# Sliding attention in blocks of 32 queries by 64 keys instead of 64 by 128

## The chip, the cores and the metric

The kernel runs on one core of a Trainium2 chip. The metric is the device time of one execution in microseconds (us); the profile calls the first to the last instruction the span.

## The reference

The kernel computes two layers of a network on 4 sequences of 1024 tokens of 128 channels, in float32. The first layer holds a two-deep block of local attention with a feed-forward part (added by half), and then the part that is changed here, a causal attention with a sliding window:

```python
H, D, window_size = (16, 64, 32)
xn = rms_norm(x)
q, k, v = jnp.split(xn @ w_qkv.T, 3, axis=-1)      # 16 heads of 64 each
q, k = apply_rope(q, cos, sin), apply_rope(k, cos, sin)
attn = jnp.einsum('bhqd,bhkd->bhqk', q, k) / math.sqrt(D)
mask = (q_pos >= k_pos) & (q_pos - k_pos <= window_size)
attn = softmax(where(mask, attn, -1e9))
out = jnp.einsum('bhqk,bhkd->bhqd', attn, v)
return out.transpose(0, 2, 1, 3).reshape(B, T, H * D) @ w_out.T
```

So a query sees itself and the 32 keys before it. After it come a mixture of experts, a linear attention and a second mixture; none of them is touched.

## The kernel before

The kernel is one program of stages that follow each other, each a block with a hand-written list of instructions per engine. The function `sliding_attention` (line 683) is one of them. Its unit `u` is one tile of 128 tokens and one half of the 16 heads, 8 heads; there are 32 tiles and so 64 units. The work of a unit is spread over several turns of a loop that every engine runs in its own fixed order, and semaphores (`after(engine, name, u)`) tie the engines together. In turn `i` TensorE does, in this order: the values of unit i-1 (`values`), masks and scores of unit i (`scores`), the transposes of the output of i-1 (`o_turn`), in every second turn a transpose of the input (`h_turn`), the projections to V and to Q and K of unit i+2 (`v_mm`, `qk_mm`), the output projection of i-1 (`y_mm`), the transposes of the probabilities P of unit i (`p0_turn`, `p1_turn`), and the transposes of K and Q of unit i+1 (`qk_turn`).

ScalarE copies what TensorE left in PSUM (K and Q turned, `kT_copy` and `qT_copy`; the input, `h_copy`; the output turned, `oT_copy`; V, `v_copy`; P turned, `pT_copy`) and computes the exponentials (`exps`, four instructions for each of two banks). VectorE normalises the output of i-1 (`reciprocals`, `normalise`), finds the maxima of the scores of i (`neg_max`), adds the output projection to X (`residual`) and does the two multiplications of the rotary embedding of i+2 (`rotary`); GpSimd adds their results.

Queries are taken in two blocks of 64 rows (`BQ`) per tile, each against the 128 keys of its own block and of the one before. K is kept transposed in a ring, so the keys of a block are one slice. The eight heads are four pairs `s` with two members `q`: member q of a pair lies on rows 64q of the array and writes bank q. The scores of a pair of heads and two blocks are four tiles of 64x64 of the array:

```python
last = nc.tensor.matmul(psS[r:r + BQ, q, s * P:(s + 1) * P], qT[z:z + HD, s, r:r + BQ],
                        kRs[z:z + HD, u % 2, s, k0 + r:k0 + r + P], ..., tile_position=(z, r))
```

The mask is a matmul with an identity that writes 0 or -1e30 before the scores are added. P (128 queries by 128 keys of a head) is transposed per head; values then multiply P by V over 128 keys, 64 queries at a time, two tiles of 128x64 of the array. V has a 65th column of ones per head that gives the sum of P. The second block finds its 128 keys in the rows of `V`; the first needs 64 keys of the tile before, and for it SyncE copies V into `VA`, shifted by 64 rows, with two DMAs per unit (lines 961, 962), each issued after V's copy and after the DMAs of the unit before have landed. `V` and `VA` have four places (`VRING`).

Of the kernel before, what the change touches and what calls it, by code (L numbers as in the profile page):

```python
# [12 lines left out]
ALU = mybir.AluOpType  # L13
# [8 lines left out]
P = 128  # L22
# [6 lines left out]
BQ = 64  # L29
HG = 8  # L30
# [49 lines left out]
def bass_macaron(nc, x_in, wqkv, qsc, ksc, wo, lng, lnb, w1, b1, w2, awqkv, awout,  # L80
# [4 lines left out]
    with ctx:  # L85
# [162 lines left out]
        def fb(name, shape, dt=F32):  # L248
# [36 lines left out]
        masks = fb("masks", [P, 2, P], BF16)  # L285
# [6 lines left out]
            "q_sum", "q_done", "k_rot", "k_done", "va")}  # L292
# [389 lines left out]

        def sliding_attention():
# [3 lines left out]
            for name in ("q_mm", "v_mm", "q_turn", "k_turn", "scores", "p0_turn", "p1_turn", "values", "o_turn", "y_mm",  # L687
                         "qT", "kT", "exp0", "exp1", "pT0", "pT1", "v", "oT", "q_cos", "q_sin", "max0", "max1", "rec",
                         "osb", "res", "q_done", "va"):
                n_w[name] += units  # L690
# [8 lines left out]
            def landed(u):  # L699
                return 32 * (base["va"] + u + 1)  # L700
# [15 lines left out]
            with nc.Block() as block:  # L716
                @block.tensor
                def _(pe):
# [25 lines left out]
                    def scores(u):  # L744
                        after(pe, "qT", u)
                        after(pe, "kT", u)
                        k0 = P * (u // 2 % KRING)
                        for q in range(2):
                            for blk in range(2):
                                r, z = blk * BQ, q * HD  # L750
                                first = 1 if u // 2 % TPB == 0 and blk == 0 else 0
                                nc.tensor.matmul(psS[r:r + BQ, q, :].rearrange("p (s n) -> p s n", n=P), idb[z:z + HD, z:z + HD],
                                                 masks[z:z + HD, first, :].unsqueeze(1).to_broadcast([HD, 4, P]),
                                                 start=True, stop=False, skip_group_check=True, tile_position=(z, r))
                        for s in range(4):
                            for q in range(2):
                                for blk in range(2):
                                    r, z = blk * BQ, q * HD
                                    last = nc.tensor.matmul(psS[r:r + BQ, q, s * P:(s + 1) * P], qT[z:z + HD, s, r:r + BQ],
                                                            kRs[z:z + HD, u % 2, s, k0 + r:k0 + r + P], start=False, stop=True,  # L760
# [3 lines left out]
                    def p0_turn(u):  # L764
                        after(pe, "exp0", u)
                        after_tile(pe, "h_act", (u + 3) // 2)
                        for s in range(4):
                            last = nc.tensor.transpose(psP[:, 0, s * P:(s + 1) * P], prob[:, 0, s, :], idt[:])
                        last.then_inc(W["p0_turn"], 1)

                    def p1_turn(u):
                        after(pe, "exp1", u)
                        after(pe, "oT", u - 1)
                        for s in range(4):
                            last = nc.tensor.transpose(psP[:, 1, s * P:(s + 1) * P], prob[:, 1, s, :], idt[:])
                        last.then_inc(W["p1_turn"], 1)

                    def values(u):
                        after(pe, "pT0", u)
                        after(pe, "pT1", u)  # L780
                        after(pe, "v", u)
                        pe.wait_ge(W["va"], landed(u))
                        after(pe, "res", u - 1)
                        for q in range(2):
                            for s in range(4):
                                for blk in range(2):
                                    r = blk * BQ
                                    v = V if blk else VA
                                    last = nc.tensor.matmul(psPO[r:r + BQ, 1 + q, s * (HD + 1):(s + 1) * (HD + 1)],
                                                            probT[:, q, s, r:r + BQ], v[:, u % VRING, 2 * s + q, :],  # L790
                                                            start=True, stop=True, tile_position=(0, r))
# [1200 lines left out]
```

## Time and profile before

| what | before |
|---|---|
| median of 3 runs | 3169.61 us (3166.34 to 3174.91) |
| the profiled execution | 3165.83 us, span 3163.8 us |
| TensorE busy (matmuls) | 2506.5 us, 79% of the span, 24614 matmuls |
| TensorE busy (weight loads) | 1841.1 us, 58% |
| VectorE, ScalarE, GpSimd busy | 1965.9, 1512.6, 1282.7 us |
| hardware DMA queue | 65536 packets, 82.88 MB, 10.4% of 16 engines |

The busy time is a sum over stages with different limits. What the change is worth is to be read from the stage that it edits, some 530 us of the span, and within it from one turn of its loop. Matmuls overlap in the array, so their busy time is not a sum of their durations.

### The profile page before, as it was taken

To read this page: it belongs to the slowest core of one execution; us is meant where nothing else is said; L and a number is where in the kernel's file an instruction comes from. 1 tells how busy PE (TensorE), PEld (TensorE's weight loads), DVE (VectorE), ACT (ScalarE), POOL (GpSimd) and SP (SyncE) were. 2 spreads that over 40 slices of the span, in tenths; PEclk is the share of its full clock that TensorE was granted. 3 is DMA by queue.
4 is the path that set the end of the run, shared out by engine and by line. 5 is a ranking of instruction groups with operands and counts; after the bars stand their busy time and mean duration, and the time that the engine had idled before them with its cause. 6 is when DMAs were issued, how large, how long until landed. Compare 5 with 4: busy or idle time off the path is not lost. (4 is left out here: it accounts for less than half of the span.)

```text
span 3163.8 us, 71405 instructions
## 1 busy us (share of the span) xinstructions
PE 2506.5 (79%) x24614; PEld 1841.1 (58%) x24614; DVE 1965.9 (62%) x4436; ACT 1512.6 (48%) x4166; POOL 1282.7 (41%) x1350
## 2 busy tenths in 40 slices
PE   3999689996699999969996899967326379993274
PEld 2777567775477777746774777746214256662042
DVE  5787458774555555557884478744584178874851
ACT  3888448883366666647885388843101021111001
POOL 2777037770033233227772177720004634430036
PEclk9999899998899999989998999978557789995568
DMA  2111101111011111111111011101201300001012
GB/s 76 32 36 32 38 15 35 33 36 41 9 34 36 35 32 36 36 52 32 34 34 44 8 33 36 32 11 43 62 0 24 57 1 0 0 0 53 0 18 35
DMA packets 77088, 95.07 MB, mean 30 GB/s; under 512 B 12928, under 2 KB 46848, under 8 KB 76032
## 3 DMA queue, kind: packets, MB, share of 16 engines
q1 hardware_dynamic: 65536, 82.88, 10.4%
q0 software_dynamic: 11264, 8.40, 1.9%
q8 instruction: 175, 2.87, 0.4%
q14 instruction: 113, 0.93, 0.1%
HBM read 27.54 MB, written 12.58 MB: 13 GB/s over the span
## 5 line engine op out<-in xcount | busy, mean ns | idle before, releaser
L635 POOL TENSOR_TENSOR t<-t 128x256 f32<-128x256 f32 x256 | 180.7, 727 | 416.4 <-DVE t L546 416.4
L950 POOL TENSOR_TENSOR qk<-t 128x512 f32<-128x512 f32 x128 | 162.1, 1288 | 402.3 <-issue 347.5
L649 POOL TENSOR_TENSOR t<-qn,comb 128x512 f32<-128x512 f32 x256 | 321.7, 1280 | 0.0
L503 ACT ACTIVATE prob<-psS,negmax 128x128 f32<-128x128 f32 x1024 | 278.7, 392 | 0.2
L555 DVE COPY kRs<-psS 128x512 f32<-128x512 f32 x128 | 88.5, 691 | 213.0 <-PE psS L361 213.0
L1341 POOL TENSOR_TENSOR lqm<-lqk,rowm 128x512 f32<-128x512 f32 x128 | 129.4, 1041 | 190.3 <-DVE lqk L1397 148.7
L1753 POOL DMA_INDIRECT xg<-yd,idx x64 | 62.1, 970 | 322.3 <-SPq L1746 303.4
L546 DVE TENSOR_TENSOR t<-psF,comb 128x512 f32<-128x512 f32 x256 | 173.7, 679 | 19.6 <-PE psF L338 12.9
L635 POOL TENSOR_TENSOR qk<-t 128x256 f32<-128x256 f32 x256 | 183.3, 740 | 0.0
L563 DVE TENSOR_REDUCE ss<-sq 128x8 f32<-128x512 f32 x256 | 172.7, 675 | 9.5 <-ACT sq L463 9.5
L510 ACT COPY probT<-psPO 128x512 f32<-128x512 f32 x256 | 148.7, 582 | 62.1 <-PE psPO L390 61.0
L426 PEld LDWEIGHTS psPO<-WO,oT 128*128 128x128 f32 x1024 | 124.8, 192 | 85.6 <-ACT oT L497 85.6
L1028 POOL COPY ybuf<-H 128x256 f32 (+1 forms) x64 | 25.4, 400 | 366.9 <-PE psPO L1040 188.5
L463 ACT ACTIVATE sq<-psF 128x512 f32<-128x512 f32 x256 | 154.4, 606 | 27.7 <-PE psF L343 23.4
L591 DVE TENSOR_REDUCE negmax<-psS 128x4 f32<-128x512 f32 x256 | 164.5, 683 | 3.6 <-PE psS L380 2.6
L902 DVE TENSOR_TENSOR t<-psF,comb 128x1024 f32<-128x1024 f32 x128 | 150.2, 1215 | 13.3 <-PE psF L728 10.6
L426 PE MATMUL psPO<-WO,oT 128*128 128x128 f32 x1024 | 146.6, 287 | 8.1 <-ACT oT L497 8.1
L1735 ACT ACTIVATE esl<-ssl 128x32 f32<-128x32 f32 x2 | 0.5, 229 | 317.9 <-DVE ssl L1723 317.9
L338 PE MATMUL psF<-WA,hB 128*128 128x512 f32 x256 | 139.0, 626 | 16.8 <-DVE t L546 12.1
L411 PE MATMUL psPO<-VA,probT 128*64 128x65 f32 x2048 | 146.3, 224 | 5.7 <-issue 5.7
L411 PE MATMUL psPO<-V,probT 128*64 128x65 f32 x2048 | 146.7, 225 | 0.0
L1600 PE MATMUL psS<-ge,onesb 128*128 128x256 bf16 x102 | 36.2, 395 | 138.9 <-DVE ge L1565 138.9
(289 smaller groups left out, 7175.3 us busy)
## 6 DMA issues: line engine op xcount, KB each, us to landing
VA<-V SPq DMA_DIRECT2D x384, 130.0 KB, 2.4
comb<-in_rope_a SPq DMA_DIRECT2D x4, 1024.0 KB, 6.4
yd<-Z SPq DMA_DIRECT2D x2, 2048.0 KB, 8.8
WA<-in_wqkv SPq DMA_DIRECT2D x4, 768.0 KB, 4.3
E<-in_ew SPq DMA_DIRECT2D x2, 1024.0 KB, 7.1
acc<-X SPq DMA_DIRECT2D x1, 2048.0 KB, 16.4
out_x<-X SPq DMA_DIRECT2D x1, 2048.0 KB, 15.6
W<-in_w SPq DMA_DIRECT2D x4, 384.0 KB, 6.4
```

Of the source, the lines that this page charges most:

```text
L411: last = nc.tensor.matmul(psPO[r:r + BQ, 1 + q, s * (HD + 1):(s + 1) * (HD + 1)], probT[:, q, s, r:r + BQ], v[:, u % VRING, 2 * s + q, :], ...
L426: last = nc.tensor.matmul(psO[:, 260:260 + C], oT[:, c, :], WO[:, c, :], start=(c == 0), stop=(c == 3))
L463: nc.scalar.activation(sq[:, a * GW:(a + 1) * GW], psF[:, a, :], ACT.Square).then_inc(W[x + "_sq"], 1)
L503: last = nc.scalar.activation(prob[:, q, s, :], psS[:, q, s * P:(s + 1) * P], ACT.Exp, bias=negmax[:, q, s:s + 1])
L510: nc.scalar.copy(probT[:, q].rearrange("p s n -> p (s n)"), psP[:, q, :]).then_inc(W[f"pT{q}"], 1)
L546: nc.vector.tensor_tensor(out[:, 0], psF[:, 0, :].rearrange("p (h d) -> p h d", d=HD), comb[:, u % TPB, x, 0].unsqueeze(1).to_broadcast([P ...
L563: nc.vector.tensor_reduce(ss[:, a * HG:(a + 1) * HG], sq[:, a * GW:(a + 1) * GW] .rearrange("p (h d) -> p h d", d=HD), AX.X, ALU.add).then ...
L591: nc.vector.tensor_reduce(negmax[:, q, :], psS[:, q, :].rearrange("p (s n) -> p s n", n=P), AX.X, ALU.max, negate=True).then_inc(W[f"max{q ...
L635: return nc.gpsimd.tensor_tensor(out[:, a, :, 32 * h:32 * h + 32], x[:, a, :, 32 * h:32 * h + 32], y[:, a, :, 32 - 32 * h:64 - 32 * h], AL ...
L649: last = nc.gpsimd.tensor_tensor(out[:, 1], qn[:, 1], comb[:, u % TPB, x, 1].unsqueeze(1) .to_broadcast([P, HG, HD]), ALU.mult)
L902: nc.vector.tensor_tensor(out[:], psF[:, 0:2, :].rearrange("p a (h d) -> p a h d", d=HD), comb[:, u // 2 % TPB, x].unsqueeze(2).to_broadca ...
L950: last = nc.gpsimd.tensor_tensor(qk2[:, u % 2, :, :, 32 * h:32 * h + 32], t1[:, :, :, 32 * h:32 * h + 32], t2[:, :, :, 32 - 32 * h:64 - 32 ...
```

## The change

Queries are taken in four blocks of 32 (`SQ`), each against 64 keys, its own block and the one before. A tile of the array is then 64 rows by 32 columns, and two members of a pair times four blocks are eight tiles. Scores of a pair take eight matmuls of 64 columns instead of four of 128, the masks eight of 256 columns instead of four of 512. P of a pair of heads is 128 queries by 2 x 64 keys (`pr`), so that one transpose turns both heads; the eight transposes in two groups become four in one (`p_turn`), and their two copies one. Values multiply 32 queries by 64 keys, eight tiles at a time. Each block and each member q needs its 64 keys of V on its own 64 rows, so SyncE lays V out per block in `VW` with ten DMAs per unit instead of two; V itself is stored by member. `neg_max` and `exps` read 64 columns per head instead of 128. On TensorE `o_turn` moves behind `v_mm`; on ScalarE `exps` moves ahead of `h_copy` and `oT_copy`. The table of the local attention's mask keeps its values.

```diff
+SQ = 32
...
-        masks = fb("masks", [P, 2, P], BF16)
+        masks = fb("masks", [P, 2, HD], BF16)
+        VW = fb("VW", [P, VRING, P // SQ, HG // 2, HD + 1])
+        pr = fb("pr", [P, 4, 2, HD])
...
-                return 32 * (base["va"] + u + 1)
+                return 160 * (u + 1)
...
                     def scores(u):
                         after(pe, "qT", u)
                         after(pe, "kT", u)
-                        k0 = P * (u // 2 % KRING)
+                        k0 = BQ - SQ + P * (u // 2 % KRING)
                         for q in range(2):
-                            for blk in range(2):
-                                r, z = blk * BQ, q * HD
+                            z = q * HD
+                            for blk in range(P // SQ):
+                                r = blk * SQ
                                 first = 1 if u // 2 % TPB == 0 and blk == 0 else 0
-                                nc.tensor.matmul(psS[r:r + BQ, q, :].rearrange("p (s n) -> p s n", n=P), idb[z:z + HD, z:z + HD],
-                                                 masks[z:z + HD, first, :].unsqueeze(1).to_broadcast([HD, 4, P]),
+                                nc.tensor.matmul(psS[r:r + SQ, q, 0:4 * HD].rearrange("p (s n) -> p s n", n=HD),
+                                                 idb[z:z + HD, z:z + SQ],
+                                                 masks[z:z + HD, first, :].unsqueeze(1).to_broadcast([HD, 4, HD]),
                                                  start=True, stop=False, skip_group_check=True, tile_position=(z, r))
                         for s in range(4):
                             for q in range(2):
-                                for blk in range(2):
-                                    r, z = blk * BQ, q * HD
-                                    last = nc.tensor.matmul(psS[r:r + BQ, q, s * P:(s + 1) * P], qT[z:z + HD, s, r:r + BQ],
-                                                            kRs[z:z + HD, u % 2, s, k0 + r:k0 + r + P], start=False, stop=True,
+                                z = q * HD
+                                for blk in range(P // SQ):
+                                    r = blk * SQ
+                                    last = nc.tensor.matmul(psS[r:r + SQ, q, s * HD:(s + 1) * HD], qT[z:z + HD, s, r:r + SQ],
+                                                            kRs[z:z + HD, u % 2, s, k0 + r:k0 + r + HD], start=False, stop=True,
                                                             skip_group_check=True, tile_position=(z, r))
                         last.then_inc(W["scores"], 1)
 
-                    def p0_turn(u):
+                    def p_turn(u):
                         after(pe, "exp0", u)
+                        after(pe, "exp1", u)
                         after_tile(pe, "h_act", (u + 3) // 2)
                         for s in range(4):
-                            last = nc.tensor.transpose(psP[:, 0, s * P:(s + 1) * P], prob[:, 0, s, :], idt[:])
+                            last = nc.tensor.transpose(psP[:, 0, s * P:(s + 1) * P],
+                                                       pr[:, s].rearrange("p q n -> p (q n)"), idt[:])
                         last.then_inc(W["p0_turn"], 1)
...
                     def values(u):
                         after(pe, "pT0", u)
-                        after(pe, "pT1", u)
                         after(pe, "v", u)
-                        pe.wait_ge(W["va"], landed(u))
+                        pe.wait_ge(W["vw"], landed(u))
                         after(pe, "res", u - 1)
-                        for q in range(2):
-                            for s in range(4):
-                                for blk in range(2):
-                                    r = blk * BQ
-                                    v = V if blk else VA
-                                    last = nc.tensor.matmul(psPO[r:r + BQ, 1 + q, s * (HD + 1):(s + 1) * (HD + 1)],
-                                                            probT[:, q, s, r:r + BQ], v[:, u % VRING, 2 * s + q, :],
-                                                            start=True, stop=True, tile_position=(0, r))
+                        for s in range(4):
+                            for q in range(2):
+                                z = q * HD
+                                for blk in range(P // SQ):
+                                    r = blk * SQ
+                                    last = nc.tensor.matmul(psPO[r:r + SQ, 1 + q, s * (HD + 1):(s + 1) * (HD + 1)],
+                                                            probT[z:z + HD, 0, s, r:r + SQ], VW[z:z + HD, u % VRING, blk, s, :],
+                                                            start=True, stop=True, tile_position=(z, r))
                         last.then_inc(W["values"], 1)
...
@@ -810,18 +809,18 @@
                             values(i - 1)
                         if inside(i):
                             scores(i)
-                        if inside(i - 1):
-                            o_turn(i - 1)
                         if inside(i + 3) and (i + 3) % 2 == 0:
                             h_turn(i + 3)
                         if inside(i + 2):
                             v_mm(i + 2)
+                        if inside(i - 1):
+                            o_turn(i - 1)
+                        if inside(i + 2):
                             qk_mm(i + 2)
                         if inside(i - 1):
                             y_mm(i - 1)
                         if inside(i):
-                            p0_turn(i)
-                            p1_turn(i)
+                            p_turn(i)
                         if inside(i + 1):
                             qk_turn(i + 1, 1, "k_turn", "exp1")
                             qk_turn(i + 1, 0, "q_turn", "exp0")
...
-                            act.wait_ge(W["va"], landed(u - 2))
-                        nc.scalar.copy(V[:, u % VRING, :, 0:HD], psF[:, 2, :].rearrange("p (h d) -> p h d", d=HD)
+                            act.wait_ge(W["vw"], landed(u - 2))
+                        nc.scalar.copy(V[:, u % VRING, :, 0:HD].rearrange("p (q s) d -> p q s d", q=2),
+                                       psF[:, 2, :].rearrange("p (s q d) -> p q s d", q=2, d=HD)
                                        ).then_inc(W["v"], 1)
...
                     def exps(u, q):
                         after(act, f"max{q}", u)
-                        after(act, f"p{q}_turn", u - 1)
+                        after(act, "p0_turn", u - 1)
                         for s in range(4):
-                            last = nc.scalar.activation(prob[:, q, s, :], psS[:, q, s * P:(s + 1) * P], ACT.Exp,
+                            last = nc.scalar.activation(pr[:, s, q, :], psS[:, q, s * HD:(s + 1) * HD], ACT.Exp,
                                                         bias=negmax[:, q, s:s + 1])
                         last.then_inc(W[f"exp{q}"], 1)
 
-                    def pT_copy(u, q):
-                        after(act, f"p{q}_turn", u)
+                    def pT_copy(u):
+                        after(act, "p0_turn", u)
                         after(act, "values", u - 1)
-                        nc.scalar.copy(probT[:, q].rearrange("p s n -> p (s n)"), psP[:, q, :]).then_inc(W[f"pT{q}"], 1)
+                        nc.scalar.copy(probT[:, 0].rearrange("p s n -> p (s n)"), psP[:, 0, :]).then_inc(W["pT0"], 1)
 
                     for i in turns:
                         if inside(i):
                             kT_copy(i)
                             qT_copy(i)
+                            exps(i, 1)
+                            exps(i, 0)
                         if inside(i + 3) and (i + 3) % 2 == 0:
                             h_copy(i + 3)
                         if inside(i - 1):
                             oT_copy(i - 1)
-                        if inside(i):
-                            exps(i, 1)
-                            exps(i, 0)
                         if inside(i + 2):
                             v_copy(i + 2)
                         if inside(i):
-                            pT_copy(i, 0)
-                            pT_copy(i, 1)
+                            pT_copy(i)
...
-                        nc.vector.tensor_reduce(negmax[:, q, :], psS[:, q, :].rearrange("p (s n) -> p s n", n=P), AX.X, ALU.max,
+                        nc.vector.tensor_reduce(negmax[:, q, :], psS[:, q, 0:4 * HD].rearrange("p (s n) -> p s n", n=HD), AX.X, ALU.max,
                                                 negate=True).then_inc(W[f"max{q}"], 1)
...
                     for u in range(units):
                         after(sp, "v", u)
                         after(sp, "values", u - VRING)
-                        if base["va"] + u > 0:
-                            sp.wait_ge(W["va"], landed(u - 1))
-                        sp.dma_start(VA[0:BQ, u % VRING], V[P - BQ:P, (u - 2) % VRING]).then_inc(W["va"], 16)
-                        sp.dma_start(VA[BQ:P, u % VRING], V[0:P - BQ, u % VRING]).then_inc(W["va"], 16)
-
+                        if u > 0:
+                            sp.wait_ge(W["vw"], landed(u - 1))
+                        for q in range(2):
+                            z, heads = q * HD, slice(4 * q, 4 * q + 4)
+                            sp.dma_start(VW[z:z + SQ, u % VRING, 0], V[P - SQ:P, (u - 2) % VRING, heads]).then_inc(W["vw"], 16)
+                            sp.dma_start(VW[z + SQ:z + HD, u % VRING, 0], V[0:SQ, u % VRING, heads]).then_inc(W["vw"], 16)
+                            for blk in range(1, P // SQ):
+                                r = (blk - 1) * SQ
+                                sp.dma_start(VW[z:z + HD, u % VRING, blk], V[r:r + HD, u % VRING, heads]).then_inc(W["vw"], 16)
...
-    def band(look):
-
-        i = (np.arange(P)[:, None] % BQ) + BQ
-        j = np.arange(P)[None, :]
-        inner = np.where((j <= i) & (j >= i - look), 0.0, -1e30)
-        return bf16_bits(np.stack([inner, np.where(j < BQ, -1e30, inner)], 1))
-
-    c["mask_w"], c["mask_s"] = band(HD), band(32)
+    def band(block):
+
+        i = (np.arange(P)[:, None] % block) + block
+        j = np.arange(2 * block)[None, :]
+        inner = np.where((j <= i) & (j >= i - block), 0.0, -1e30)
+        return bf16_bits(np.stack([inner, np.where(j < block, -1e30, inner)], 1))
+
+    c["mask_w"], c["mask_s"] = band(BQ), band(SQ)
```

## Rows read from the trace of the kernel before

**Rows 1.** Busy time by engine, clock and DMA in a stretch of the sliding stage.
```profile
core 0: us, PE busy (x) PEld busy (x) DVE busy (x) ACT busy (x) POOL busy (x), PEclk, DMA share, GB/s
864.00:1376.00 512.00, 509.93 (x6422) 389.69 (x6414) 295.27 (x437) 333.01 (x918) 159.55 (x126) 1.00 0.15 34
```

**Rows 2.** Timeline of TensorE, one turn: start, us, engine, line, operation, tiles, count.
```profile
1106.56 0.27 PE L789 MATMUL psPO<-VA,probT 128*64 128x65 f32 x1
...
1106.67 0.22 PE L789 MATMUL psPO<-VA,probT 128*64 128x65 f32 x1
...
1107.49 0.22 PE L789 MATMUL psPO<-VA,probT 128*64 128x65 f32 x1
...
1107.64 0.41 PE L752 MATMUL psS<-masks,idb 64*64 64x512 bf16 x4
1107.88 1.04 PE L759 MATMUL psS<-kRs,qT 64*64 64x128 f32 x32
1108.86 0.66 PE L797 MATMUL psPO<-idt,osb 128*128 128x128 f32 x4
1109.35 1.02 PE L734 MATMUL psF<-WA,hB 128*128 128x512 f32 x2
1110.21 1.88 PE L728 MATMUL psF<-WA,hB 128*128 128x512 f32 x4
1111.93 1.05 PE L804 MATMUL psPO<-WO,oT 128*128 128x128 f32 x8
1112.82 0.60 PE L768 MATMUL psPO<-idt,prob 128*128 128x128 f32 x4
...
1113.69 1.04 PE L740 MATMUL psS<-idt,qk 128*128 128x128 f32 x8
1114.66 0.27 PE L789 MATMUL psPO<-VA,probT 128*64 128x65 f32 x1
```

**Rows 3.** Groups by line and shape: the masks (busy us, mean ns, idle before).
```profile
L752 PE MATMUL psS<-masks,idb 64*64 64x512 bf16 x248 | 25.4, 400 | 0.2
```

**Rows 4.** Timeline of ScalarE over the same turns.
```profile
1101.45 0.27 ACT L860 COPY hB<-psPO 128x128 f32<-128x128 f32 x1 [2.25 <-PE psPO L721]
1101.62 0.59 ACT L865 COPY oT<-psPO 128x512 f32<-128x512 f32 x1
1102.09 2.19 ACT L871 ACTIVATE prob<-psS,negmax 128x128 f32<-128x128 f32 x8
1104.10 0.66 ACT L854 COPY V<-psF 128x512 f32<-128x512 f32 x1
1105.36 1.08 ACT L878 COPY probT<-psPO 128x512 f32<-128x512 f32 x2 [0.60 <-PE psPO L768]
1106.32 0.60 ACT L839 COPY kRs<-psS 128x512 f32<-128x512 f32 x1
1106.79 0.62 ACT L847 COPY qT<-psS 128x512 f32<-128x512 f32 x1
...
1113.45 1.07 ACT L878 COPY probT<-psPO 128x512 f32<-128x512 f32 x2 [0.77 <-PE psPO L768]
```

**Rows 5.** Timeline of VectorE over the same turn.
```profile
1107.76 0.21 DVE L909 RECIPROCAL rec<-psPO 128x8 f32<-128x8 f32 x1 [0.29 <-PE psPO L789]
1108.00 0.69 DVE L915 TENSOR_TENSOR osb<-psPO,rec 128x512 f32<-128x512 f32 x1
1109.00 1.29 DVE L921 TENSOR_REDUCE negmax<-psS 128x4 f32<-128x512 f32 x2 [0.31 <-PE psS L759]
1113.02 0.29 DVE L927 TENSOR_TENSOR X<-X,psPO 128x128 f32<-128x128 f32 x1 [2.73 <-PE psPO L804]
1113.22 2.35 DVE L902 TENSOR_TENSOR t<-psF,comb 128x1024 f32<-128x1024 f32 x2
```

**Rows 6.** SyncE's issues in one turn (timeline), and landing of the second's line.
```profile
1104.78 0.46 SPq L961 DMA_DIRECT2D VA<-V  x1
1105.28 0.60 SPq L962 DMA_DIRECT2D VA<-V  x1
...
DMA to landing us min/median/max: 2.3/2.4/3.2
```

More of the change, by code:

```diff
@@ L291, in bass_macaron @@
             "v", "oT", "q_cos", "q_sin", "q_ss", "k_ss", "q_ssm", "k_ssm", "k_norm", "max0", "max1", "rec", "osb", "res",
-            "q_sum", "q_done", "k_rot", "k_done", "va")}
+            "q_sum", "q_done", "k_rot", "k_done", "va", "vw")}
         n_w = {k: 0 for k in W}
@@ L686, in sliding_attention @@
             base = dict(n_w)
-            for name in ("q_mm", "v_mm", "q_turn", "k_turn", "scores", "p0_turn", "p1_turn", "values", "o_turn", "y_mm",
-                         "qT", "kT", "exp0", "exp1", "pT0", "pT1", "v", "oT", "q_cos", "q_sin", "max0", "max1", "rec",
-                         "osb", "res", "q_done", "va"):
+            for name in ("q_mm", "v_mm", "q_turn", "k_turn", "scores", "p0_turn", "values", "o_turn", "y_mm",
+                         "qT", "kT", "exp0", "exp1", "pT0", "v", "oT", "q_cos", "q_sin", "max0", "max1", "rec",
+                         "osb", "res", "q_done"):
                 n_w[name] += units
@@ L769, in p0_turn @@
                         last.then_inc(W["p0_turn"], 1)
-                    def p1_turn(u):
-                        after(pe, "exp1", u)
-                        after(pe, "oT", u - 1)
-                        for s in range(4):
-                            last = nc.tensor.transpose(psP[:, 1, s * P:(s + 1) * P], prob[:, 1, s, :], idt[:])
-                        last.then_inc(W["p1_turn"], 1)
                     def values(u):
                         after(pe, "pT0", u)
-                        after(pe, "pT1", u)
@@ L781, in values @@
                         after(pe, "v", u)
-                        pe.wait_ge(W["va"], landed(u))
+                        pe.wait_ge(W["vw"], landed(u))
                         after(pe, "res", u - 1)
-                        for q in range(2):
-                            for s in range(4):
-                                for blk in range(2):
-                                    r = blk * BQ
-                                    v = V if blk else VA
-                                    last = nc.tensor.matmul(psPO[r:r + BQ, 1 + q, s * (HD + 1):(s + 1) * (HD + 1)],
-                                                            probT[:, q, s, r:r + BQ], v[:, u % VRING, 2 * s + q, :],
-                                                            start=True, stop=True, tile_position=(0, r))
+                        for s in range(4):
[6 more added lines that the diff above has]
+                                                            start=True, stop=True, tile_position=(z, r))
```

## The prediction

> **What bounds the kernel now.** I read the busy time by stretches first, because only one stage is edited. The sliding stage holds the 512 us of [rows 1]: TensorE is busy 509.93 us of them, VectorE 295, ScalarE 333, GpSimd 160, at a granted clock of 1.00 (the 2.4 GHz level). So the stage looks bound by TensorE. A stage is 64 turns of one pattern, and the second view is the timeline of one turn on TensorE [rows 2]: from the first values matmul (1106.56) to the next turn's first (1114.66) it is 8.10 us. By starts: values 1.08, masks 0.24, scores 0.98, turn of the output 0.49, V projection 0.86, Q and K projections 1.72, output projection 0.89, the two turns of P 0.87, turns of Q and K 0.97. The reader is to see that nothing is loose in it, and also how the small tiles run: 32 score matmuls of about 0.27 us each fit in 1.04 us, so four tiles run at once, at 0.98 / 32 = 31 ns per matmul.
>
> The third and fourth views, ScalarE and VectorE in the same turns [rows 4, 5], show that "TensorE-bound" is only just true. The copies of P, K and Q follow each other without a hole, 1105.36 to 1107.41, and the masks start at 1107.64: values has just covered ScalarE's copies of K and Q. A shorter values phase alone would be paid back as a wait for Q. Last I read the queue of SyncE [rows 6], because the change multiplies its DMAs.
>
> **The change part by part** (per turn; the total is 64 turns).
>
> *Scores, masks, values.* Scores go from 16 matmuls of 64x64 tiles over 128 columns to 32 of 64x32 over 64 columns; each is recorded twice (f32), so 32 records become 64. Values go from 32 to 64 records of 65 columns. Masks go from 4 of 512 columns to 8 of 256. From the first values matmul to the output's turn the stretch is now 1108.86 - 1106.56 = 2.30 us. What a record costs with eight tiles at once no row shows. Lower bound: eight overlap as four do; values now advance by (1107.49 - 1106.67) / 14 = 0.058 us per step of 65 columns, so eight records per 0.058 us, 7 ns each. Upper bound: the pace of today's streams, 27 ns per record (the Q and K projections take 1.72 / 4 = 0.43 per 512 columns, so eight steps of 128 columns take 0.86 of the 0.98, 27 ns per record; the other 0.12 is the changeover to whole-array work), of which nothing proves that it comes from the array. The nearest row is that of the masks: four of 0.400 us each are over in 0.41 [rows 2, 3], so four matmuls with their weight loads start within 0.01 us. That speaks for the lower end; but it is a burst of four, not a stream of 144, so I take 10 ns. Then: values 0.1 + 63 x 0.010 = 0.73, masks 0.1, scores 0.63 + 0.12 of changeover: 1.58 instead of 2.30, 0.72 less (at 7 ns 1.20, 1.10 less).
>
> A rule speaks against it. The Trainium skill, "TensorE: Matmul & The Clock Gate", section "Wait — 56ns, not 53.3ns?", states that start-to-start never drops below about 25 ns however few the columns. If it held over all tiles together, 64 records would take 1.6 us and the packing would lose time. Here it does not hold across tiles in a burst, by the mask row; for a long stream no row decides, and it is the second rival.
>
> *P.* Two heads share a transpose: four instead of eight, 0.87 / 2 = 0.44 less on TensorE, and one copy of P instead of two on ScalarE, 0.48 less. TensorE's own turn: 8.10 - 0.72 - 0.44 = 6.94 us, or 6.56 at 7 ns.
>
> *Exponentials and maxima.* Each exponential has 64 columns instead of 128. Eight take 1104.10 - 1102.09 = 2.01 us now, 0.25 each. A 128-column copy holds ScalarE for 0.17 and a 512-column one for 0.47 [rows 4], so 64 columns are worth (0.47 - 0.17) / 6 = 0.05: 0.20 each, 1.6 in all (between 1.0 and 2.01). A maximum reads 256 columns instead of 512: 1.29 / 2 = 0.645 now, the reciprocal of 8 columns takes 0.21 [rows 5], the middle is 0.43 (0.32 to 0.645).
>
> *The order.* ScalarE now does the exponentials before the copy of the output, so the output projection, which needs that copy, waits for scores, maxima and exponentials. This closes a loop through three engines, and it is where the gain stops. From the start Y of an output projection: residual at Y + 1.09 (1113.02 - 1111.93), rotary 0.20 later, two rotaries 2.27, reciprocal 0.24, normalisation 0.61 (0.69 less 0.08 of overlap between neighbours: the residual takes 0.29 and the rotary starts 0.20 after it), first maximum 0.43, to ScalarE 0.1, exponentials 1.6, copy of h in every second turn 0.17 / 2 = 0.08, copy of the output 0.59 and 0.12 to TensorE (P's copies end at 1106.44, values start at 1106.56): the next output projection at Y + 7.33. This loop holds none of the shortened matmuls. The side inputs arrive in time: values end at Y + 2.3 + 0.73 = 3.0 and the reciprocal starts at Y + 3.56; the copies of P, K and Q begin at Y + 0.89 + 0.63 = 1.52 and end 0.48 + 0.48 + 0.62 later, Y + 3.1, when scores start; the maxima could start at Y + 3.1 + 0.73 + 0.3 = 4.1 and do at 4.41. TensorE reaches the output projection at Y + 3.1 + 0.85 + 0.86 + 0.49 + 1.72 = 7.02. So 7.33 from the loop, 7.02 from TensorE behind the copies. Moving the output's turn behind the V projection costs nothing: it is then ready at Y + 5.4, over a microsecond before ScalarE copies it.
>
> *V by DMA.* SyncE issues ten DMAs a turn instead of two (for each half of the heads two of 32 rows and three of 64, rows of 4 x 65 x 4 = 1040 bytes). It waits for all of the last turn's before it issues the next ones. Issue to issue is 0.50 us, the last is landed 2.4 us after its issue [rows 6]: 9 x 0.50 + 2.4 + 0.1 = 7.0 us per turn, just hidden under 7.33. At the 0.60 of the second DMA and 0.04 between instructions it is 9 x 0.64 + 2.5 = 8.26, and then SyncE is the bound. I take 7.0, because the 0.60 is that of a DMA in front of a semaphore wait and nine of the ten stand in front of another DMA. Behind SyncE only values wait, and V's copy two turns on, with about a turn of slack. The Trainium skill, "DMA: Bandwidth & Descriptors", section "Rules for kernel authors", would coalesce small transfers and says that below 64 KB mostly overhead is paid; here the overhead falls on SyncE, idle today, so it costs nothing until the sum above passes the turn.
>
> **Sum.** Loop, TensorE and SyncE give 7.33, 7.02 and 7.0; the longest sets the turn, and I round to 7.35. 64 x (8.10 - 7.35) = 48 us. The profiled execution took 3165.8 (span 3163.8 and 2.0 around it), 3.8 below the median of the runs, 3169.6. 3165.8 - 48 = 3117.8, and 3.8 for the median: 3122 us. The rivals below are counted from the median.
>
> **Rivals.**
> 1. *SyncE becomes the bound:* 8.26 per turn. For it: the 0.60 row, ten DMAs behind one wait, a landing of up to 3.2 us. Against: 0.46 is the duration when a DMA follows. 64 x 0.16 = 10 us more, less the turn of slack (8 us): about 3171, no change. It decides from a pitch of 0.62 on.
> 2. *The stream of small matmuls is bound by issue* (slower): 27 ns per record, the pace of the streams in [rows 2]. Values 0.1 + 1.70, masks and scores 72 x 0.027 + 0.12 = 2.06: 3.86 instead of 2.30; with P's 0.44 saved TensorE's turn is 8.10 + 1.56 - 0.44 = 9.22, 64 x 1.12 = 72 us more: 3242. It decides from about 19 ns per record, where the stretch is 2.30 + 0.44 and TensorE's turn 8.10 again. Against it is the mask row alone.
> 3. *The pieces mesh better:* exponentials at 0.15 each and maxima at 0.35 take 0.5 off the loop, and records at 7 ns bring TensorE to 6.6; SyncE, with landings of 2.2, to 6.8. The turn is 6.85: 64 x 1.25 = 80 us less, 3090.
> 4. *In between:* 14 ns per record make the stretch 2.08 and TensorE's turn 8.10 - 0.22 - 0.44 = 7.44: 3127. It belongs to the forecast's own range.
>
> **Chances.** Forecast with its range of record costs, turn of 7.0 to 7.7 (3099 to 3144): 0.64. Rival 3: 0.12. SyncE as bound: 0.10. Issue-bound and slower: 0.14. A measurement of this kernel tells 0.3% from no change, 9.5 us. Slower by more: rival 2, 0.14. The same: most of rival 1, 0.08. Faster: the rest, 0.78. The range reaches from rival 3 to rival 1: 3088 to 3170; it leaves out rival 2 and the tails.
>
> **What the profile after would show.** The turn, from values to values, at 7.35 us. Values and scores at about 0.7 us each and eight tiles within a few ns of each other; steps of 27 ns would mean rival 2. One transpose group and one copy of P. TensorE waiting in front of the output projection for ScalarE's copy of the output, VectorE almost without a hole from the residual to the maxima. SyncE's wait for the landing followed at once by the next ten issues would mean rival 1; a pause for V's copy between them means slack. The granted clock at 1.00; if it fell to the 1.2 GHz level because TensorE waits more, every term above would be wrong. Wrong would also be a loop priced too short: the latencies between engines of about 0.1 rest on single neighbours.

## The result and the profile after

The changed kernel takes 3207.32 us (median of four, 3201.24 to 3211.80) against 3167.98 for the kernel before on the same chip: ratio 1.0118, 95% interval 1.0105 to 1.0130. The change is slower by 39 us; the prediction said 3122 and faster. The profiled execution has a span of 3207.6 us.

The busy time of the sliding stage after, in the columns of [rows 1]:
```profile
854.00:1440.00 586.00, 494.36 (x10656) 351.15 (x10656) 270.01 (x463) 286.53 (x874) 161.51 (x128) 0.96 0.25 62
```
TensorE, VectorE and ScalarE all do less than before, and the stage is longer: 84% of it is TensorE busy, where [rows 1] had 99.6% and the whole stage before, 854 to 1390 us, 98% (524.51 of 536 us). All of the loss is waiting. From the first values matmul of a turn to that of the next, the mean over the 64 turns is 8.855 us (before 8.146); nine of ten turns lie between 7.62 and 10.1, the middle half between 8.37 and 9.15.

One turn on TensorE after, in the columns of [rows 2]:
```profile
1109.90 0.86 PE L788 MATMUL psPO<-VW,probT 64*32 64x65 f32 x64 [1.27 <-ACT probT L878]
1110.88 0.30 PE L755 MATMUL psS<-masks,idb 64*32 64x256 bf16 x8
1111.00 0.93 PE L764 MATMUL psS<-kRs,qT 64*32 64x64 f32 x64
1111.86 1.12 PE L736 MATMUL psF<-WA,hB 128*128 128x512 f32 x2
1113.52 1.88 PE L730 MATMUL psF<-WA,hB 128*128 128x512 f32 x4
1115.23 1.05 PE L803 MATMUL psPO<-WO,oT 128*128 128x128 f32 x8
1116.12 0.60 PE L774 MATMUL psPO<-idt,pr 128*128 128x128 f32 x4
1116.56 1.04 PE L742 MATMUL psS<-idt,qk 128*128 128x128 f32 x8
1118.41 0.86 PE L788 MATMUL psPO<-VW,probT 64*32 64x65 f32 x64 [0.82 <-ACT probT L878]
```
The small tiles run as forecast: 64 records of values in 0.86 us with the last one's 0.22, 10 ns apart; scores the same; eight masks at once. What is new are the pauses of about 1 us in front of values, which wait for ScalarE's copy of P. ScalarE in the same turn, in the columns of [rows 4]:
```profile
1108.78 0.59 ACT L853 COPY V<-psF 128x512 f32<-128x512 f32 x1 [2.74 <-DMA VW<-V]
1109.26 0.59 ACT L878 COPY probT<-psPO 128x512 f32<-128x512 f32 x1
1109.73 0.61 ACT L838 COPY kRs<-psS 128x512 f32<-128x512 f32 x1
1110.21 0.62 ACT L846 COPY qT<-psS 128x512 f32<-128x512 f32 x1
1112.43 1.75 ACT L871 ACTIVATE pr<-psS,negmax 128x64 f32<-128x64 f32 x8 [1.60 <-DVE negmax L919]
1114.01 0.64 ACT L865 COPY oT<-psPO 128x512 f32<-128x512 f32 x1
```
The copy of P is late because it is queued behind the copy of V, and that waits 2.74 us for a landing of V's blocks. SyncE's queue, in the columns of [rows 6]:
```profile
1108.78 0.54 SPq L961 DMA_DIRECT2D VW<-V  x1
1109.36 0.59 SPq L962 DMA_DIRECT2D VW<-V  x1
1109.99 2.58 SPq L965 DMA_DIRECT2D VW<-V  x3
1112.61 0.59 SPq L961 DMA_DIRECT2D VW<-V  x1
1113.25 0.59 SPq L962 DMA_DIRECT2D VW<-V  x1
1113.88 1.87 SPq L965 DMA_DIRECT2D VW<-V  x3
1117.27 0.54 SPq L961 DMA_DIRECT2D VW<-V  x1
```
The same landing starts the copy of V and the next ten issues at 1108.78; the last of these begins at 1115.16 and the next unit's first at 1117.27. SyncE never rests except for landings. The chains of waits from 880 to 1400 us (engine, line, releaser: us in all, times, longest), first SyncE's, then ScalarE's:
```profile
SPq L958 <- DMA VW<-V: 85.0, 58, 2.4
```
```profile
ACT V L853 <- DMA VW<-V: 126.1, 56, 3.3
```

### The profile page after: what moved, and what is told of

Its sections match the earlier page's. It is cut to its first block and busy times, and to the rows that moved or that the text cites. A ratio compares the mean times of both kernels' runs of the same rounds, so it can differ in the third digit from the quotient of the medians.

```text
span 3207.6 us, 79920 instructions
## 1 busy us (share of the span) xinstructions
PE 2471.1 (77%) x28710; PEld 1789.7 (56%) x28710; DVE 1928.2 (60%) x4436; ACT 1456.4 (45%) x4102; POOL 1282.1 (40%) x1350
## 5 line engine op out<-in xcount | busy, mean ns | idle before, releaser
L871 ACT ACTIVATE pr<-psS,negmax 128x64 f32<-128x64 f32 x512 | 111.6, 329 | 130.5 <-DVE negmax L919 130.5
L925 DVE TENSOR_TENSOR X<-X,psPO 128x128 f32<-128x128 f32 x64 | 18.4, 287 | 232.5 <-PE psPO L803 232.5
```

## The experiments

The first two take SyncE out of the turn in two ways; the third puts its queue alone into the kernel before. The experiments change the number of lines of `kernel.py`, so the same step can carry another line number, mostly by two (the copy of V is L853 in the changed kernel and L855 in e4_both).

**e1_parity: SyncE waits for the unit before the last.** All ten DMAs stay, with two semaphores by the unit's parity.
```diff
-                return 160 * (u + 1)
+                return W[f"vw{u % 2}"], 160 * (u // 2 + 1)
...
-                        if u > 0:
-                            sp.wait_ge(W["vw"], landed(u - 1))
+                        if u > 1:
+                            sp.wait_ge(*landed(u - 2))
```


> SyncE theory: a unit of V takes SyncE 10 issues of 0.64 us, about 0.4 of long issues and 2.1 us of landing, 8.8 us. Without the wait for the last unit's landing it is about 7.3 us, so the turn falls to the loop of the prediction, 7.4 us: 3207 - 64 x 1.4 = 3120 us. Rival, the order on ScalarE (the exponentials ahead of the output's copy) makes the loop 8.8 us long by itself: no change, 3207 us. Rival, TensorE's instruction supply or the pace of the small tiles sets the turn: no change, 3207 us.

**e2_direct: eight DMAs instead of ten.** Two of the blocks that the DMAs copy lie in `V` already on the right rows; values read them there.
```diff
-   probT[z:z + HD, 0, s, r:r + SQ], VW[z:z + HD, u % VRING, blk, s, :],
+   probT[z:z + HD, 0, s, r:r + SQ], V[z:z + HD, u % VRING, 4 * q + s, :] if blk == 1 + 2 * q else
+                                    VW[z:z + HD, u % VRING, blk, s, :],
...
-                            for blk in range(1, P // SQ):
+                            for blk in (2, 3 - 2 * q):
```


> SyncE theory: two issues fewer, 2 x 0.64 = 1.3 us less per unit, so 7.5 us per turn: 3207 - 64 x 1.3 = 3124 us. Both rivals: 3207 us.

**e3_dummy: the kernel before with SyncE's queue of the change.** Eight more DMAs of V per unit into a tensor that nobody reads, on a semaphore of their own, waited for at the places where the changed kernel waits.
```diff
                         pe.wait_ge(W["va"], landed(u))
+                        pe.wait_ge(W["vw"], 128 * (u + 1))
...
                             act.wait_ge(W["va"], landed(u - 2))
+                            act.wait_ge(W["vw"], 128 * (u - 1))
...
+                        if u > 0:
+                            sp.wait_ge(W["vw"], 128 * u)
```


> The kernel before with ten DMAs per unit and the same waits; eight of them write a buffer that nothing reads. SyncE theory: the unit takes SyncE 8.5 to 8.8 us although no matmul and no order has changed: 3168 + 64 x 0.5 = 3200 us. Both rivals: 3168 us, because the DMAs are hidden.

Measured: e1_parity 3164.01 (0.9976, 0.9960 to 0.9992), e2_direct 3157.92 (0.9953, 0.9937 to 0.9970), each against the kernel before, so 43 and 49 us less than the change. e3_dummy 3192.51 (1.0064, 1.0043 to 1.0085): the queue alone costs the kernel before 24 us, with its 64x64 tiles as they were. (The mean turn of e3_dummy is 8.471, where 8.5 to 8.8 was expected.) That SyncE sets the turn is shown from both sides; that this was the whole loss is refuted, since both stopped some 40 us above what the forecast's loop gives. The queue of e3_dummy also shows how [rows 6] was misread (SyncE's timeline):
```profile
1101.95 0.46 SPq L966 DMA_DIRECT2D VA<-V  x1
1102.45 0.60 SPq L967 DMA_DIRECT2D VA<-V  x1
1103.09 0.60 SPq L970 DMA_DIRECT2D VW<-V  x1
1103.74 1.88 SPq L973 DMA_DIRECT2D VW<-V  x3
```
The short issue is the first after a pause. Those that follow take 0.60, whether a DMA or a wait stands behind them, 0.64 from start to start; 40 of 570 (875 to 1365 us) take longer, and all 40 lie beside an instruction packet (on these below).

**e4_both: e1_parity and e2_direct together.**

> Eight DMAs and no wait for the last unit's landing. SyncE theory: SyncE needs about 6 us per unit and is no longer the bound; the turn is the loop through VectorE, ScalarE and TensorE, 7.35 us: 3117 to 3125 us, the same as without the wait alone. If the instruction supply of TensorE (a scores stream broken by about 1 us in 20 of 64 turns) is on the path, about 20 us more: 3140 us. Rival order: 3207 us.

Measured 3156.44 (0.9953, 0.9936 to 0.9969), above the 3140 expected with broken streams on the path, and no better than e2_direct, so SyncE is out of the way. The mean turn is 7.991, but the quickest twentieth ends at 7.24 and the median is 7.52. A quick turn on TensorE and on VectorE, from timelines:
```profile
1099.75 1.05 PE L805 MATMUL psPO<-WO,oT 128*128 128x128 f32 x8
...
1103.02 0.93 PE L764 MATMUL psS<-kRs,qT 64*32 64x64 f32 x64
1103.87 1.13 PE L736 MATMUL psF<-WA,hB 128*128 128x512 f32 x2
...
1106.99 1.05 PE L805 MATMUL psPO<-WO,oT 128*128 128x128 f32 x8
```
```profile
1100.84 0.29 DVE L927 TENSOR_TENSOR X<-X,psPO 128x128 f32<-128x128 f32 x1 [3.39 <-PE psPO L805]
1101.05 2.35 DVE L902 TENSOR_TENSOR t<-psF,comb 128x1024 f32<-128x1024 f32 x2
1103.31 0.20 DVE L909 RECIPROCAL rec<-psPO 128x8 f32<-128x8 f32 x1
1103.55 0.69 DVE L915 TENSOR_TENSOR osb<-psPO,rec 128x512 f32<-128x512 f32 x1
1104.15 0.74 DVE L921 TENSOR_REDUCE negmax<-psS 128x4 f32<-128x256 f32 x2
```
From output projection to output projection it is 7.24, and VectorE has no hole from the residual to the maxima: the forecast's loop of 7.33, as drawn. The output projection's weight loads (PEld) wait for the end of that loop, the copy of the output, in nearly every turn (880 to 1365 us: us in all, times, longest):
```profile
PEld psPO L805 <- ACT oT L867: 31.3, 55, 2.5
```
Its matmuls wait for the same copy only once: the loop and TensorE's own row of work end together, so that the 7.24 belongs to both. A slow turn of the same kernel looks like this on TensorE:
```profile
973.80 0.46 PE L764 MATMUL psS<-kRs,qT 64*32 64x64 f32 x26
976.00 0.63 PE L764 MATMUL psS<-kRs,qT 64*32 64x64 f32 x38 [1.75 <-issue]
976.56 1.47 PE L736 MATMUL psF<-WA,hB 128*128 128x512 f32 x2
977.83 1.06 PE L798 MATMUL psPO<-idt,osb 128*128 128x128 f32 x4
978.68 2.85 PE L730 MATMUL psF<-WA,hB 128*128 128x512 f32 x4
981.37 1.05 PE L805 MATMUL psPO<-WO,oT 128*128 128x128 f32 x8
```
The stream of scores stops after 26 of 64, and no semaphore is waited for ("issue"). After it the projections run at half pace for a while: single 512-column matmuls take 0.85 us, the 1.2 GHz level (the granted clock is 0.69 between 976.5 and 982.0), and the three lines up to the output projection take 4.8 us where the quick turn has 3.1. Call it a break when two neighbouring records of one line start over 0.6 us apart, the projections at half pace left out. Between 875 and 1365 us TensorE has 26 breaks, 37.4 us in all from start to start; the changed kernel has 23 (27.2 us), the kernel before and e3_dummy none. (The expectations below count 29, with three projections at half pace.) In the DMA records each of the 26 has a 16 KB packet of the instruction queue beside it, which starts 0.3 to 2.1 us before the break, and the break ends 1.2 to 1.6 us after the packet does. Three theories: TensorE's instructions come too slowly; V's DMAs hold up these packets; or something in the tiles themselves stalls.

**e7_nodma: e4_both without V's DMAs.** `VW` is set to ones once, and values read these ones; the waits for the landings go with the DMAs.
```diff
+                dve.memset(VW[:], 1.0)
...
-                @block.sync
-                def _(sp):
-                    for u in range(units):
...
-                        pe.wait_ge(*landed(u))
```


> The eight-DMA kernel with no V DMAs at all: the buffer of V per block is set to 1 once (some 4 us) and values read that, so the output is not the reference's. Theory now: what is left over the loop of 7.3 us is TensorE waiting for its own instruction stream, 16 KB (256 instructions) per fetch, because values, masks and scores are 272 instructions in about 2 us. Then the broken streams stay without the DMAs and the time is about 3150 us. Rival: the fetch is late because the V DMAs hold the DMA engines; then the breaks go and the time is 3117 to 3125 us.

**e8_half: e4_both with half of the values.** The other half is left out.
```diff
-                            for q in range(2):
+                            for q in range(1):
```


> The eight-DMA kernel with the values of member 0 of each pair only (member 1 keeps what an earlier stage left), so the output is not the reference's: 64 of 341 TensorE instructions per turn less, 208 in a row instead of 272, as against 136 before. Instruction theory: the breaks become few and short, the turn is the loop, 7.35 us (values are not in the loop), 3117 to 3128 us. Rival, DMA contention, or anything else that does not depend on the number of instructions: 3150 us and more.

Measured: e7_nodma 3153.75 (0.9959, 0.9945 to 0.9974), 26 breaks: without a single DMA of V nothing changes, so contention with them is refuted. e8_half 3116.05 (0.9850, 0.9828 to 0.9871), 5 breaks. Halving one stream of small matmuls takes some 40 us off. It is not the shorter stream that saves them: the quickest turns stay at 7.23 us (7.24 in e4_both), and the mean falls from 7.991 to 7.443. The waits of TensorE's line of scores, e4_both and then e8_half (880 to 1365 us):
```profile
PE psS L764 <- issue: 27.1, 20, 2.0
```
```profile
PE psS L764 <- issue: 4.2, 5, 1.1
```

**e12_more_instr: the kernel before with as many TensorE instructions as the change.** No 64x32 tiles, no new DMAs.
```diff
                         k0 = P * (u // 2 % KRING)
+                        for n in range(17):
+                            for q in range(2):
+                                for blk in range(2):
+                                    r, z = blk * BQ, q * HD
+                                    nc.tensor.matmul(psS[r:r + BQ, q, 0:8], idb[z:z + HD, z:z + HD],
+                                                     masks[z:z + HD, 0, 0:8], ..., tile_position=(z, r))
```


> The kernel before with 68 matmuls of 8 columns ahead of the masks (136 TensorE instructions with their weight loads, which write into a bank that the masks then overwrite; the result stays the reference's): the row of TensorE instructions without a long matmul grows from 136 to 272 and the turn's from 209 to 345, as in the changed kernel, with two DMAs a turn as before. By the pace of 10 ns per small matmul the work itself is 0.7 us a turn, 45 us. If instructions come too slowly, breaks of over 0.6 us within a line appear, 20 to 40 in the stage where the kernel before has none, worth some 30 to 45 us more: 3240 to 3260. If the breaks belong to the change's DMAs, to its 64x32 tiles or to f32 weight loads, there are none and the time is 3205 to 3225; a pace of 27 ns would show in the records as 1.8 us a turn.

Measured 3237.83 (1.0205, 1.0173 to 1.0237), 66 us more than the kernel before: between the rival's 3225 and the 3240 expected, so the time alone does not decide; the breaks do. Two turns of it on TensorE:
```profile
979.69 0.70 PE L752 MATMUL psS<-masks,idb 64*64 64x8 bf16 x65
982.16 0.20 PE L752 MATMUL psS<-masks,idb 64*64 64x8 bf16 x3 [1.77 <-issue]
...
1103.03 0.71 PE L752 MATMUL psS<-masks,idb 64*64 64x8 bf16 x68
1103.59 0.39 PE L758 MATMUL psS<-masks,idb 64*64 64x512 bf16 x4
1103.81 0.82 PE L765 MATMUL psS<-kRs,qT 64*64 64x128 f32 x23
1105.81 0.54 PE L765 MATMUL psS<-kRs,qT 64*64 64x128 f32 x9 [1.19 <-issue]
```
The 68 matmuls start within 0.56 us, 8 ns apart, and 19 breaks (27.6 us) appear where the kernel before has none, one under the 20 to 40 expected; the rival had none. The quick turn is 8.63 to 8.69, the mean 9.307: about 0.5 us of a turn is the added work, about 0.65 the breaks. The number of TensorE instructions in a row makes the breaks.

The traces also tell where the breaks fall. Count TensorE's instructions in order of their starts (matmuls, weight loads and semaphore waits; one turn of e4_both has 341): each break of e4_both comes a whole multiple of 256 instructions after the one before, within one instruction. The same holds in the changed kernel and in every experiment that has breaks, and 256 is also what one instruction packet holds (worked out below). Three turns are 1023 instructions, almost four times 256, so the same place in the scores comes up in every third turn. In e8_half, with 277 a turn, 13 times 256 is twelve turns, and its five breaks are 12, 12, 12 and 13 turns apart. Not every multiple breaks: in e4_both all that fall into the scores up to 1360 us do, 21, and none of the 39 that fall into values, at the start of the row.

**e10_act, e11_spread_only, e9_spread: the order on two engines.** e10_act is e4_both with ScalarE's copy of the output ahead of the exponentials, as in the kernel before. e11_spread_only is e4_both with the V projection between values and scores, so that two matmul groups of long instructions split the row of small ones. e9_spread has both.
```diff
# ScalarE (e10_act, e9_spread)
-                            exps(i, 1)
-                            exps(i, 0)
                         ...
                             oT_copy(i - 1)
+                        if inside(i):
+                            exps(i, 1)
+                            exps(i, 0)
# TensorE (e11_spread_only, e9_spread)
                             values(i - 1)
+                        if inside(i + 2):
+                            v_mm(i + 2)
                         if inside(i):
                             scores(i)
```


> The eight-DMA kernel with only the copy of the output ahead of the exponentials again. Loop theory: the unbroken turn falls from 7.25 to about 7.05 us (TensorE's own work), the breaks stay: 3142 us. Rival, the loop was not the bound: the unbroken turn stays at 7.25 us or grows, 3156 us or more.

> e4_both with the V projection moved between values and scores on TensorE, and ScalarE's order left as it is. If TensorE's streams of small tiles break because its instructions come too slowly, the spreading alone takes the breaks within a line from 29 to under 10 in the stage. The rotary now waits later for nothing, but the copy of the output still stands behind the exponentials, and the scores start 0.86 us later on that loop's side input: the turn without breaks is 7.3 to 7.6 and the time 3130 to 3140 us. If the gain of e9_spread came from the order on ScalarE together with the moved projection, and not from the breaks, the time stays within 0.3% of e4_both, 3147 to 3165.

> The eight-DMA kernel with the copy of the output ahead of the exponentials again and the V projection between values and scores. Instruction theory: 0.86 us between the two streams gives the fetch that much, and the breaks shrink by it, from about 1.5 to 0.7 us in a third of the turns; the loop no longer holds the exponentials, TensorE's own 7.0 us is left: 7.2 us per turn, 3110 us. If the order on ScalarE was worth nothing: 3130 us. Rival without instruction supply: the breaks stay.

| kernel | time, us | ratio to before (95%) | breaks, us | turn, mean / quickest 5% |
|---|---|---|---|---|
| e4_both | 3156.44 | 0.9953 (0.9936 to 0.9969) | 26, 37.4 | 7.991 / 7.24 |
| e10_act | 3147.86 | 0.9944 (0.9923 to 0.9964) | 25, 31.9 | 7.791 / 7.15 |
| e11_spread_only | 3179.37 | 1.0022 (1.0010 to 1.0035) | 19, 17.7 | 8.420 / 7.98 |
| e9_spread | 3126.94 | 0.9890 (0.9870 to 0.9909) | 6, 5.8 | 7.497 / 7.24 |

e10_act came out at 3148 where 3142 was expected, with quickest turns of 7.15 instead of 7.05, and its interval overlaps that of e4_both: that this order gains by itself is not shown in the time. It does open the loop: the output projection's weight loads wait for the copy of the output in 2 turns, not 55.

e11_spread_only missed both of its expectations. It has fewer and shorter breaks, but it is some 20 us slower than e4_both. The scores start 0.86 later, the maxima at Y + 5.0 instead of 4.41 by the prediction's terms, and as the copy of the output still stands behind the exponentials, the loop becomes 7.33 + 0.6 = 7.9 (7.98 measured). TensorE's wait for that copy (880 to 1380 us) says so:
```profile
PE psPO L805 <- ACT oT L867: 26.4, 52, 0.6
```
With the copy ahead of the exponentials the later scores cost nothing: e9_spread is below the kernel before by 1.1%, and by 80 us below the change. Its stage is TensorE's again, 465 of 476 us:
```profile
864.00:1340.00 476.00, 465.32 (x10546) 331.99 (x10544) 257.50 (x441) 281.10 (x863) 157.38 (x125) 1.00 0.22 56
```
It took 3127 where 3110 was expected, and 3130 if the order on ScalarE were worth nothing. The order on ScalarE shows no clear gain by itself (e10_act), but 40 to 50 us once the V projection is moved: e11_spread_only differs from e9_spread in that order alone. The median turn of 7.39 against 7.24 shows small rests of the same kind, most of them too short to count as breaks: where a multiple of 256 falls into the scores, the rest is 0.54 on average, against 1.5 in e4_both. One of the longer cuts the scores after 27 records:
```profile
1103.15 0.46 PE L764 MATMUL psS<-kRs,qT 64*32 64x64 f32 x27
1104.47 0.63 PE L764 MATMUL psS<-kRs,qT 64*32 64x64 f32 x37 [0.86 <-issue]
```

## Why the prediction was wrong

The step that failed is *V by DMA*, and one term was missing from the sum altogether.

**V by DMA: 9 x 0.50 + 2.4 + 0.1 = 7.0, "just hidden".** The pitch is 0.637, not 0.50. I gave the 0.46 of [rows 6] to "a DMA follows" when it belongs to "a pause came before". The term also lacked the long issues: 73 of 548 in 875 to 1365 us take 0.85 us more than the others on average, 10 x 73 / 548 x 0.85 = 1.1 us per unit, and each of them coincides with an instruction packet: 73 of the 74 packets of queue q8 in that window have one long issue beside them (none of the 120 issues of the kernel before is long). With 1.0 of that in the nine steps and 2.12 from the last issue to the next unit's first: 9 x 0.637 + 1.0 + 2.12 = 8.85, the measured turn. Against the kernel with SyncE out of the way (e4_both) this is 8.855 - 7.991 = 0.86 per turn, 55 us over 64 turns; measured, 51 us.

**"About a turn of slack" behind SyncE.** It is used once. From then on every copy of V waits for a landing, and the copies of P, K and Q are queued behind it on ScalarE, so the whole turn follows SyncE.

**Rival 1** was the right mechanism with the right pitch (0.64), priced at 8.26 a turn because the long issues were not in it, and held at 0.10 on a row that two neighbours cannot decide.

**The missing term: TensorE's instructions.** Values, masks and scores are 2 x (64 + 8 + 64) = 272 matmul and weight-load instructions in a row instead of 136, the turn 341 instead of 214 with its semaphore waits (the expectation of e12_more_instr says 209). I priced the array for this stream and never asked whether the instructions come at that pace. The instruction queue on the profile's page answers (packets, MB, share), before and after:
```profile
q8 instruction: 175, 2.87, 0.4%
```
```profile
q8 instruction: 207, 3.39, 0.5%
```
64 x 128 more matmuls and weight loads came in 32 more packets of 16 KB, 256 to a packet; e8_half has 64 x 64 fewer than e4_both in 16 packets fewer, and e12_more_instr 64 x 136 more than the kernel before in 34 packets more, 256 again. One stream of small tiles is a whole packet's worth within some 1.7 us, and a packet alone takes 1.2 (median in e4_both; the longest 1.6). This is worth some 40 us (e4_both to e8_half). In the changed kernel itself it hides at least in part behind SyncE, whose sum alone gives the turn. With SyncE out of the way and one stream halved, e8_half runs in 3116, where the forecast had 3122: the two account for the whole miss, though that kernel leaves out half of the values. The Trainium skill, "Runtime: NRT & Kernel Launch", section "Instruction fetch mechanics", gives the 16 KiB blocks of 256 instructions, which agrees with the 256 above, and calls the cost of a block boundary "mostly hidden"; the breaks of up to 2.2 us in e4_both and e12_more_instr show where that ends.

**What held.** The record pace of 10 ns held (10.2 measured); rival 2's 27 ns is refuted, in a stream of 64 as in the mask row. The eight exponentials (1.6 forecast, 1.58 to the start of the next copy), the maxima (0.43, measured 0.38) and the loop of 7.33 (7.24) came out as forecast. The loop was real (e11_spread_only lengthens it by 0.6 and the quickest turns follow, to 7.98), but TensorE's own row, forecast at 7.02, ends beside it: with the loop opened in e10_act the quickest turns are 7.15. Two slower things stood in front of both. The clock did fall, as the prediction feared, to 0.96 for the stage. It fell eight times between 875 and 1365 us, each time just after or within a rest of TensorE of 0.5 to 2 us, in front of values or in a break; that the rests are the cause is read from this order alone. A mean of 0.97 over these 490 us is some 30 us at the 1.2 GHz level, by estimate at most 15 us lost.

**What stays open.** That the supply of instructions causes the breaks rests on their number (e8_half, e12_more_instr), on the steps of 256 and on the packets' times; which turns break follows from the steps of 256. Why the next packet comes too late at the scores and in time at values, what starts a fetch, and why an issue on SyncE takes longer beside a packet, was not settled.

## What to carry to other kernels

When work is cut into smaller tiles, price the instructions as well as the array: count the TensorE instructions in a row without a long matmul (here 272, more than the 256 of a packet), and try something long in between. When DMAs multiply on one queue, take the pitch from a row of several, not from a pair, and ask which in-order engine waits for the landing and what is queued behind it. Moving a step on one engine can cost what the same move saves once the order on a second engine is changed too, so try the two orders together before dropping either (3179 and 3148 alone, 3127 together).

## What the runs showed of the hardware

- Eight 64x32 tiles at once sustain a record every 10 ns over 64 records, and 8-column matmuls on 64x64 tiles one every 8 ns over 68.
- A stream of 272 TensorE instructions in 1.7 us meets its supply: breaks of 0.6 to 2.2 us within a line, 26 in the 490 us of e4_both, each beside a 16 KB instruction packet and each a multiple of 256 instructions (within one) after the last. After three of them the projections ran for a while at the 1.2 GHz level (0.85 us per 512 columns).
- On SyncE the first DMA after a pause is issued in 0.46 to 0.54 us, those behind it 0.64 apart; one issue beside nearly every instruction packet (73 of 74 in the changed kernel) takes 0.85 longer.
